# Products with delta u from diagonals on TensorE, and nine states weighted in place on VectorE

## The chip, the cores and the metric

The kernel runs on one core of a Trainium2 chip. The metric is the device time of one launch in microseconds (us); lower is better.

## The reference

The model is one selective-scan (Mamba-like) block over a 16x16 image in four directions, then banded attention and a mixture of experts. The change touches only the scan. For each direction k and each of 16 states n (64 "states" in all), over 512 tokens and 128 channels:

```python
def step(h, inp):
    dt, bt, ct, ut = inp
    h = jnp.exp(dt[..., None] * A) * h + (dt * ut)[..., None] * bt[:, None, :]
    return (h, jnp.einsum('bdn,bn->bd', h, ct))
```

So a state needs a decay (exp), an input to the scan (delta u times the row B_n), the scan itself, and a weighting of its result by the row C_n, summed over the states.

## The kernel before

Channels lie on 128 partitions and the 2 x 256 tokens along the free dimension, so each state is a handful of 128x512 instructions. ScalarE makes the decay, VectorE scans, GpSimd multiplies the result by a row of C that a DMA has broadcast to all partitions (`cr`, 256 KB a state), and TensorE sums the weighted results in PSUM (it transposes them on the way). The scan's input comes into one of four PSUM banks in one of three ways: TensorE spreads the row of B and VectorE multiplies it by delta u (12 states of the first direction); a DMA broadcasts the row of B and VectorE multiplies it (17 states, `FED`); or ScalarE scales delta u by token and TensorE transposes it (35 states, `SCALED`). Bank n % 4 can take the input of state n once state n - 4 has been scanned; GpSimd works behind VectorE, and the sum on TensorE lags five states. SyncE issues the row loads in the order of the states, six rows ahead of the weighting. After the 64 states come attention and experts, which the change doesn't touch.

Of the kernel before, what the change touches and what calls it, by code (L numbers as in the profile page):

```python
# [12 lines left out]
T = B * L  # L13
# [30 lines left out]
TIMES_AT = [8, N + 2, 2 * N + 2]  # L44
PROJECT_AT = [4, 11]
TURN_AT = [2, N - 2, N + 12, 2 * N + 12]
SPREAD_AT = [N - 1, 2 * N - 1, 3 * N - 1]
STORE_AT = [8, N + 2]
FED = [N + j for j in (0, 1, 4, 7, 11, 15)] + [2 * N + j for j in (0, 3, 6, 9, 12, 15)] + [3 * N + j for j in (0, 3, 6, 9, 12)]
SCALED = [11, 12, 14, 15] + [n for n in range(N, K * N) if n not in FED]  # L50
B_ROWS = 4
B_LEAD = 3
# [11 lines left out]
def hybrid_kernel(nc, x_grp, x_chan, x_tok, in_proj, conv_w, conv_b, xproj, dt_wb, a_logs, d_skip,  # L64
                  out_proj, w_qkv, w_router, w_up, w_down, out):
    ctx = ExitStack()
    with ctx:
# [67 lines left out]
        br = sb("br", [D, B_ROWS, T])  # L135
        c_rows = nc.dram_tensor("c_rows", (N, T), FP32, kind="Internal").ap()
# [38 lines left out]
        ysb = sb("ysb", [P, T])  # L175

# [29 lines left out]
        left_ready, last_weighted = sem("left_ready"), sem("last_weighted")  # L206
# [19 lines left out]
        b_row_in = [sem(f"b_row_in{i}") for i in range(B_ROWS)]  # L226
        du_spread = sem("du_spread")
# [27 lines left out]
        def row_slot(n):  # L255
            return n % ROWS
# [5 lines left out]
        def turned_through(n):  # L262

            return n + 1 - sum(m <= n for m in FED)

        def used_through(n):

            return n + 1 - sum(m <= n for m in SCALED)

        def b_slot(n):  # L270
            return FED.index(n) % B_ROWS

# [37 lines left out]
        BANKS_DU = (None, 5, 4, 2)  # L310
# [11 lines left out]
        def _(sp):  # L322
# [42 lines left out]
            def row_of(n, c):  # L365
                k, j = n // N, n % N
                if k == 0:
                    return c_rows[j:j + 1]
                at = (2 * c + k % 2) * N + j
                return bc_rows[k // 2, at:at + 1]  # L370

            def load_b(n):
                i = FED.index(n)
                if i >= B_ROWS:
                    sp.wait_ge(b_used, used_through(FED[i - B_ROWS]))
                sp.dma_start(br[:, i % B_ROWS], row_of(n, 0).broadcast_to([P, T])).then_inc(b_row_in[i % B_ROWS], 16)

            sp.wait_ge(rows_kept, 1)
            sp.dma_start(c_rows, cb[N:2 * N]).then_inc(rows_out, 16)
            sp.wait_ge(rows_out, 16)  # L380
            for n in range(K * N):
                if n in STORE_AT:
                    store_rows(STORE_AT.index(n))
                if n >= ROWS:
                    sp.wait_ge(weighted, n - ROWS + 1)
                sp.dma_start(cr[:, row_slot(n)], row_of(n, 1).broadcast_to([P, T])).then_inc(row_in[row_slot(n)], 16)
                if n + B_LEAD in (N, 2 * N):
                    sp.wait_ge(rows_out, 16 * ((n + B_LEAD) // N + 1))
                if n + B_LEAD in FED:
                    load_b(n + B_LEAD)  # L390
# [27 lines left out]
        def _(pool):  # L418
# [48 lines left out]
            def body(k, i):  # L467
                for q in range(BODY):
                    n = k * N + BODY * i + q
                    if n == K * N - 1:  # L470
                        break
                    wait(pool, scanned, n + 1)
                    pool.wait_ge(row_in[row_slot(n)], row_loads(n))
                    wait(pool, summed, n - BODY + 1)
                    nc.gpsimd.tensor_tensor(hc[:, q], hs[:, q], cr[:, row_slot(n)], ALU.mult).then_inc(weighted, 1)  # L475
                    if n in TIMES_AT:
                        times_u(k + 1)
# [22 lines left out]
        def _(act):  # L500
# [40 lines left out]
            def scale_state(n):  # L541

                j, k = SCALED.index(n), n // N
                act.wait_ge(bt_kept, 1 + k // 2)
                if k:
                    act.wait_ge(dut_ready, k + 1)
                else:
                    act.wait_ge(dut_kept, 1)
                if j >= SCALED_SLOTS:
                    act.wait_ge(b_ready, turned_through(SCALED[j - SCALED_SLOTS]))  # L550
                for t in range(NT):
                    by_token = ps[:, BANKS_TURN[k], t * P:(t + 1) * P] if k else du_tok[:, t, :]
                    last = nc.scalar.activation(scaled[:, j % SCALED_SLOTS, t, :], by_token, ACT.Copy,  # L553
                                                scale=b_tok[:, t, k // 2, k % 2 * N + n % N:k % 2 * N + n % N + 1])
                last.then_inc(scaled_ready, 1)
# [7 lines left out]
            def body(k, i):  # L563
# [4 lines left out]
                for q in range(BODY):  # L568
# [9 lines left out]
                    if n == 2:  # L578
                        act.wait_ge(flip_ready, 1)
                        nc.scalar.activation(of_odd(a_log[:], 1), of_odd(ps[:, BANK_Y, 0:K * N], 1), ACT.Copy).then_inc(odd_kept, 1)  # L580
                        nc.scalar.activation(b_dt[:, 1::2], ps[:, BANK_Y, K * N + 1:K * N + K:2], ACT.Copy).then_inc(odd_kept, 1)
                        keep_b(0)
                    elif n == 4:
                        act.wait_ge(dut_ready, 1)
                        nc.scalar.activation(du_tok[:].rearrange("p t d -> p (t d)"), ps[:, BANKS_TURN[0], :],
                                             ACT.Copy).then_inc(dut_kept, 1)
                    elif n == 10:
                        keep_b(1)
# [76 lines left out]
        def _(dve):  # L665
# [72 lines left out]
            def times_b(n):  # L738
                k, q = n // N, n % BODY
                if n in SCALED:  # L740
                    return
                if n % N == 0:
                    if k:
                        dve.wait_ge(du_spread, k)
                    else:
                        dve.wait_ge(du_ready, 1)
                if n in FED:
                    dve.wait_ge(b_row_in[b_slot(n)], 16 * (FED.index(n) // B_ROWS + 1))
                    dve.wait_ge(scanned, n - BODY + 1)
                    nc.vector.tensor_tensor(driven(q), br[:, b_slot(n)], ps[:, BANKS_DU[k], :], ALU.mult).then_inc(b_used, 1)  # L750
                else:
                    dve.wait_ge(b_ready, n + 1)
                    nc.vector.tensor_tensor(driven(q), driven(q), du[:, 0, :], ALU.mult).then_inc(b_used, 1)  # L753

            def scan(n):
                q = n % BODY
                dve.wait_ge(da_ready, n + 1)
                if n in SCALED:
                    dve.wait_ge(b_ready, turned_through(n))
                else:  # L760
                    dve.wait_ge(b_used, used_through(n))
                wait(dve, weighted, n - BODY + 1)
                nc.vector.tensor_tensor_scan(hs[:, q, :], da[:, n % AHEAD].rearrange("p b l -> p (b l)"),  # L763
                                             driven(q), 0.0, ALU.mult, ALU.add).then_inc(scanned, 1)

            def body(k, i):

                for q in range(BODY):
                    n = k * N + BODY * i + q
                    if n in (0, BODY):  # L770
                        times_b(n)
                    if n + 1 != BODY and n and n + 1 < K * N:
                        times_b(n + 1)
                    scan(n)
                    if n == 0:
                        times_b(1)

# [14 lines left out]
            dve.wait_ge(scanned, K * N)  # L792
            dve.wait_ge(row_in[row_slot(K * N - 1)], row_loads(K * N - 1))
            dve.wait_ge(summed, K * N - BODY)
            nc.vector.tensor_tensor(hc[:, BODY - 1], hs[:, BODY - 1], cr[:, row_slot(K * N - 1)], ALU.mult).then_inc(last_weighted, 1)
# [154 lines left out]
        def _(pe):  # L950
# [74 lines left out]
            def sum_state(q, n):  # L1025

                last_state = n == K * N - 1
                if last_state:
                    pe.wait_ge(last_weighted, 1)
                else:  # L1030
                    pe.wait_ge(weighted, n + 1)
# [27 lines left out]
            def spread_du(k):  # L1059
                nc.tensor.matmul(ps[:, BANKS_DU[k], :], ident[:], du[:, k % 2, :], start=True, stop=True).then_inc(du_spread, 1)  # L1060
# [5 lines left out]
            def body(k, i):  # L1066
                for q in range(BODY):
                    n = k * N + BODY * i + q
                    if n >= BODY:
                        wait(pe, scanned, n - BODY + 1)  # L1070
                        if n in SCALED:
                            turn_scaled(n)
                        elif n not in FED:
                            spread_b(k, n)
# [9 lines left out]
                    if n in TURN_AT:  # L1084
# [7 lines left out]
                        else:  # L1092
                            pe.wait_ge(b_used, used_through(2 * N - 1))
# [9 lines left out]
                    elif n in SPREAD_AT:  # L1103
                        spread_du(1 + SPREAD_AT.index(n))
# [16 lines left out]
            def transpose_qk():  # L1121
                pe.wait_ge(b_used, used_through(3 * N - 1))
# [230 lines left out]
```

## Time and profile before

| | |
|---|---|
| time, median of 3 | 193.86 us (193.7 to 193.92) |
| time of the profiled execution | 192.66 us |
| its span | 190.9 us |
| PE, DVE, ACT, POOL busy | 166.9, 150.7, 132.1, 97.3 us |
| first and last weighting in the chain of waits | 24.2 us, 107.2 us |
| share of GpSimd's weighting in the chain | 23% of the span |
| DMA | 29.06 MB, 24,029 packets |

The span is what the profiler recorded between the first and the last instruction; the time of a run is a little longer. The 64 states take from about 18 to 107 us. An engine's busy time counts all the kernel; PE is TensorE, DVE VectorE, ACT ScalarE, POOL GpSimd, SP SyncE.

### The profile page before, as it was taken

What the parts mean: (1) busy time and instruction counts of PE and PEld (TensorE: products, weight loads), DVE (VectorE), ACT (ScalarE), POOL (GpSimd) and SP (SyncE); (2) the same over time, 40 slices, a digit from 0 to 9 for tenths busy, and PEclk for the clock granted to TensorE, in tenths of its full rate; (3) what the DMA queues carried; (4) which work ended last, traced back from release to release, by engine and by line L of the source; (5) the groups of instructions that cost most, each with busy time, mean ns of one, the idle gap of its engine ahead of it and who ended that gap; (6) DMA issues with size and microseconds to landing.
All of it is one profiled execution on the core that took longest, in us unless ns stands there. A gap on an engine that the chain in (4) does not pass through costs nothing.

```text
span 190.9 us, 2997 instructions
## 1 busy us (share of the span) xinstructions
PE 166.9 (87%) x905; PEld 93.9 (49%) x907; DVE 150.7 (79%) x253; ACT 132.1 (69%) x300; POOL 97.3 (51%) x100
## 2 busy tenths in 40 slices
PE   7899997888678886886796799989999999999993
PEld 2344647565456664665565567655333333343332
DVE  6486999999999999999999765846777706888503
ACT  3639999999999999999998015556736606666200
POOL 6427189999999999999999400000000315000000
PEclk9999999999999999999999789999999999999998
DMA  4793487689869997889887897000000452000000
GB/s 140 161 217 75 128 270 237 197 279 277 286 206 277 298 298 244 231 323 310 259 275 204 196 207 122 0 0 0 2 3 3 133 109 71 19 3 0 0 0 27
DMA packets 24029, 29.06 MB, mean 152 GB/s; under 512 B 8217, under 2 KB 12798, under 8 KB 24014
## 3 DMA queue, kind: packets, MB, share of 16 engines
q1 hardware_dynamic: 23694, 28.72, 52.7%
q10 hardware_dynamic: 320, 0.16, 0.3%
q8 instruction: 7, 0.11, 0.3%
q14 instruction: 8, 0.07, 0.2%
HBM read 28.43 MB, written 0.44 MB: 151 GB/s over the span
## 4 chain that ended last, share of the span: by engine, by line
PE 40%; POOL 25%; DMA 17%; issue 8%; DVE 4%; ACT 3%; SPq 2%; POOLq 0%; DVEq 0%; ACTq 0%
POOL rings L475 23%; PE ps L1254 18%; PE ps L1274 10%; DMA cr<-bc_rows 8%; DMA cr<-c_rows 7%; DMA w_conv<-conv_w_dram 2%; PE ps L954 2%; POOL du L465 2%; PE ps L994 1%; PE ps L1034 1%; DMA c_rows<-cb 1%; ACT si L650 1%; ACT L558 1%; PE ps L1310 1%; PE ps L1171 1%
## 5 line engine op out<-in xcount | busy, mean ns | idle before, releaser
L475 POOL TENSOR_TENSOR rings<-rings,cr 128x512 f32<-128x512 f32 x63 | 78.0, 1294 | 5.8 <-DMA cr<-c_rows 5.0
L763 DVE TENSOR_TENSOR_SCAN rings<-rings,ps 128x512 f32<-128x512 f32 x64 | 73.8, 1203 | 0.1
L1034 PE MATMUL ps<-ident,rings 128*128 128x128 f32 x256 | 40.9, 284 | 15.8 <-POOL rings L475 12.5
L572 ACT ACTIVATE rings<-delta,a_neg 128x510 f32<-128x510 f32 x64 | 50.2, 874 | 0.0
L1034 PEld LDWEIGHTS ps<-ident,rings 128*128 128x128 f32 x256 | 28.5, 142 | 28.8 <-POOL rings L475 15.0
L650 ACT ACTIVATE si<-ps 128x512 f32<-128x512 f32 (+1 forms) x44 | 26.3, 597 | 23.0 <-PE ps L1254 23.0
L1254 PE MATMUL ps<-fd,wup 64*128 64x512 f32 (+1 forms) x136 | 40.3, 600 | 0.8 <-DVE fd L869 0.5
L553 ACT ACTIVATE scaled<-ps,b_tok 128x128 f32<-128x128 f32 x124 | 40.8, 564 | 0.0
L927 DVE TENSOR_TENSOR rings<-ps,si 128x512 f32<-128x512 f32 (+1 forms) x31 | 21.2, 689 | 13.5 <-ACT si L650 13.2
L497 POOL TENSOR_TENSOR fdg<-fd,gb 64x512 f32<-64x512 f32 x4 | 5.0, 1272 | 50.1 <-DMA gb<-g_rows 50.1
L1254 PEld LDWEIGHTS ps<-fd,wup 64*128 64x128 f32 (+1 forms) x136 | 15.7, 182 | 22.9 <-DVE rings L927 12.2
L1042 PE MATMUL ps<-ident,scaled 128*128 128x128 f32 x140 | 22.0, 280 | 1.9 <-DVE rings L763 1.5
L1042 PEld LDWEIGHTS ps<-ident,scaled 128*128 128x128 f32 x140 | 15.5, 141 | 6.1 <-DVE rings L763 4.9
L1254 PE MATMUL ps<-fdg,wup 64*128 64x512 f32 (+1 forms) x40 | 18.3, 602 | 0.0
L1274 PE MATMUL ps<-rings,wdn 128*64 128x512 f32 x64 | 15.2, 597 | 0.0
L954 PE MATMUL ps<-warm 128*128 128x512 bf16 x32 | 10.2, 458 | 1.5 <-DVE warm L674 1.2
L750 DVE TENSOR_TENSOR ps<-br,ps 128x512 f32<-128x512 f32 x17 | 11.5, 676 | 0.0
L1274 PEld LDWEIGHTS ps<-rings,wdn 128*64 128x64 f32 x64 | 4.6, 136 | 10.2 <-issue 7.7
L927 DVE TENSOR_TENSOR cr<-ps,si 128x512 f32<-128x512 f32 (+1 forms) x11 | 7.5, 689 | 1.7 <-ACT si L650 1.6
L753 DVE TENSOR_TENSOR ps<-ps,du 128x512 f32<-128x512 f32 x12 | 8.0, 679 | 0.0
L942 DVE TENSOR_TENSOR ysb<-ps,du 128x128 f32<-128x128 f32 x4 | 0.9, 284 | 7.9 <-PE ps L1284 7.9
L622 ACT ACTIVATE sd<-mv,eps 128x4 f32<-128x4 f32 x1 | 0.3, 297 | 9.3 <-DVE mv L816 9.3
(220 smaller groups left out, 183.2 us busy)
## 6 DMA issues: line engine op xcount, KB each, us to landing
cr<-bc_rows SPq DMA_DIRECT2D x48, 256.0 KB, 4.3
br<-bc_rows SPq DMA_DIRECT2D x17, 256.0 KB, 4.7
cr<-c_rows SPq DMA_DIRECT2D x16, 256.0 KB, 4.2
wup<-w_up_dram SPq DMA_DIRECT2D x8, 341.0 KB, 5.2
wdn<-w_down_dram SPq DMA_DIRECT2D x4, 160.0 KB
wdn<-w_down_dram SPq DMA_DIRECT2D x4, 128.0 KB
gb<-g_rows SPq DMA_DIRECT2D x4, 128.0 KB, 4.8
delta<-g_rows SPq DMA_DIRECT2D x4, 128.0 KB, 4.0
```

Source lines behind the costliest of these rows:

```text
L475: nc.gpsimd.tensor_tensor(hc[:, q], hs[:, q], cr[:, row_slot(n)], ALU.mult).then_inc(weighted, 1)
L553: last = nc.scalar.activation(scaled[:, j % SCALED_SLOTS, t, :], by_token, ACT.Copy, scale=b_tok[:, t, k // 2, k % 2 * N + n % N:k % 2 * N ...
L572: nc.scalar.activation(da[:, n % AHEAD, :, 1:L], delta[:, k, :].rearrange("p (b l) -> p b l", b=B)[:, :, 1:L], ACT.Exp, scale=a_neg[:, k * ...
L650: nc.scalar.activation(si[0:rows, S % 2, :], ps[0:rows, BANK_H + 2 * (S % 3), :], ACT.Silu).then_inc(silu_ready, 1)
L750: nc.vector.tensor_tensor(driven(q), br[:, b_slot(n)], ps[:, BANKS_DU[k], :], ALU.mult).then_inc(b_used, 1)
L763: nc.vector.tensor_tensor_scan(hs[:, q, :], da[:, n % AHEAD].rearrange("p b l -> p (b l)"), driven(q), 0.0, ALU.mult, ALU.add).then_inc(sc ...
L927: nc.vector.tensor_tensor(gated(S)[0:rows], linear, si[0:rows, S % 2, :], ALU.mult).then_inc(glu_ready, 1)
L954: nc.tensor.matmul(ps[:, bank, :], warm[:, 0:P], warm[:], start=True, stop=True)
L1034: last = nc.tensor.matmul(by_token[:, ::-1] if n // N % 2 else by_token, hc[:, q % BODY, t * P:(t + 1) * P], ident[:], start=False, stop=l ...
L1042: last = nc.tensor.transpose(driven(n % BODY)[:, t * P:(t + 1) * P], scaled[:, j % SCALED_SLOTS, t, :], ident[:])
L1254: last = nc.tensor.matmul(ps[0:rows, BANK_H + 2 * (S % 3) + which, :], weights[:, at:at + rows], tokens, start=True, stop=True)
L1274: last = nc.tensor.matmul(ps[e * C:(e + 1) * C, bank, :], wdn[0:rows, pair, tile, :], gated(STEPS * pair + s)[0:rows], start=first, stop=j ...
```

## The change

The class of states whose row of B was broadcast by DMA and multiplied on VectorE is gone. In its place 27 states (`DIAG`) get their input from TensorE as a true product: delta u by token (kept in SBUF) times a 128x128 diagonal matrix of B values for each of four blocks of tokens. The diagonals are loaded, 256 KB a state, from one of four images in DRAM that were filled with zeros once; before each load, a DMA writes the 512 values of the row of B onto the diagonals of the image, one four-byte element at a time. VectorE multiplies only in the first six states. In nine states (`OWN`, one of them VectorE's already) VectorE scans in place in PSUM and also does the weighting in place of GpSimd. ScalarE scales 31 states instead of 35, and keeps delta u by token for each direction.

```diff
-TIMES_AT = [8, N + 2, 2 * N + 2]
+TIMES_AT = [6, N + 2, 2 * N + 2]
 PROJECT_AT = [4, 11]
-TURN_AT = [2, N - 2, N + 12, 2 * N + 12]
-SPREAD_AT = [N - 1, 2 * N - 1, 3 * N - 1]
+TURN_AT = [2, 10, N + 12, 2 * N + 12]
+KEEP_TOK_AT = [4, N - 3, 2 * N - 3, 3 * N - 3]
 STORE_AT = [8, N + 2]
-FED = [N + j for j in (0, 1, 4, 7, 11, 15)] + [2 * N + j for j in (0, 3, 6, 9, 12, 15)] + [3 * N + j for j in (0, 3, 6, 9, 12)]
-SCALED = [11, 12, 14, 15] + [n for n in range(N, K * N) if n not in FED]
-B_ROWS = 4
-B_LEAD = 3
+BY_VECTOR = list(range(6))
+DIAG = [6, 7, 8, 9, 10, 13] + [k * N + j for k in range(1, K) for j in (0, 3, 5, 7, 10, 12, 14)]
+SCALED = [n for n in range(K * N) if n not in BY_VECTOR and n not in DIAG]
+OWN = [9, 14, N + 4, N + 11, 2 * N + 4, 2 * N + 11, 3 * N + 4, 3 * N + 11, K * N - 1]
+DIAG_SLOTS = 4
+IMAGE_LEAD = 6
+DIAG_LEAD = 3
...
-        br = sb("br", [D, B_ROWS, T])
-        c_rows = nc.dram_tensor("c_rows", (N, T), FP32, kind="Internal").ap()
+        dg = sb("dg", [P, DIAG_SLOTS, NT, P])
+        images = nc.dram_tensor("images", (DIAG_SLOTS, P, NT * P), FP32, kind="Internal").ap()
+        c_rows = nc.dram_tensor("c_rows", (2 * N, T), FP32, kind="Internal").ap()
...
-            def load_b(n):
-                i = FED.index(n)
-                if i >= B_ROWS:
-                    sp.wait_ge(b_used, used_through(FED[i - B_ROWS]))
-                sp.dma_start(br[:, i % B_ROWS], row_of(n, 0).broadcast_to([P, T])).then_inc(b_row_in[i % B_ROWS], 16)
+            sp.wait_ge(pool_step, 21)
+            for i in range(DIAG_SLOTS):
+                sp.dma_start(images[i], pr[:, 0:2, :].rearrange("p t l -> p (t l)")).then_inc(images_zero, 16)
+
+            def load_image(n):
+                i = DIAG.index(n)
+                if i >= DIAG_SLOTS:
+                    sp.wait_ge(diag_in[i % DIAG_SLOTS], 16 * (i // DIAG_SLOTS))
+                at = images[i % DIAG_SLOTS]
+                diagonal = bass.AP(tensor=at.tensor, offset=at.offset, ap=[[NT * P + 1, P], [P, NT], [1, 1]])
+                sp.dma_start(diagonal, row_of(n, 0).rearrange("o (t p) -> p t o", t=NT),
+                             allow_slow_non_contiguous=True).then_inc(image_in[i % DIAG_SLOTS], 16)
+
+            def load_diag(n):
+                i = DIAG.index(n)
+                if i >= DIAG_SLOTS:
+                    sp.wait_ge(b_ready, DIAG[i - DIAG_SLOTS] + 1)
+                sp.wait_ge(image_in[i % DIAG_SLOTS], 16 * (i // DIAG_SLOTS + 1))
+                sp.dma_start(dg[:, i % DIAG_SLOTS].rearrange("p t c -> p (t c)"),
+                             images[i % DIAG_SLOTS]).then_inc(diag_in[i % DIAG_SLOTS], 16)
 
             sp.wait_ge(rows_kept, 1)
-            sp.dma_start(c_rows, cb[N:2 * N]).then_inc(rows_out, 16)
+            sp.dma_start(c_rows, cb[0:2 * N]).then_inc(rows_out, 16)
             sp.wait_ge(rows_out, 16)
+            sp.wait_ge(images_zero, 16 * DIAG_SLOTS)
             for n in range(K * N):
+                if n + IMAGE_LEAD in (N, 2 * N):
+                    sp.wait_ge(rows_out, 16 * ((n + IMAGE_LEAD) // N + 1))
+                if n + IMAGE_LEAD in DIAG:
+                    load_image(n + IMAGE_LEAD)
                 if n in STORE_AT:
                     store_rows(STORE_AT.index(n))
                 if n >= ROWS:
-                    sp.wait_ge(weighted, n - ROWS + 1)
+                    wait_weighted(sp, n - ROWS)
                 sp.dma_start(cr[:, row_slot(n)], row_of(n, 1).broadcast_to([P, T])).then_inc(row_in[row_slot(n)], 16)
-                if n + B_LEAD in (N, 2 * N):
-                    sp.wait_ge(rows_out, 16 * ((n + B_LEAD) // N + 1))
-                if n + B_LEAD in FED:
-                    load_b(n + B_LEAD)
+                if n + DIAG_LEAD in DIAG:
+                    load_diag(n + DIAG_LEAD)
...
-                    if n == K * N - 1:
-                        break
-                    wait(pool, scanned, n + 1)
-                    pool.wait_ge(row_in[row_slot(n)], row_loads(n))
-                    wait(pool, summed, n - BODY + 1)
-                    nc.gpsimd.tensor_tensor(hc[:, q], hs[:, q], cr[:, row_slot(n)], ALU.mult).then_inc(weighted, 1)
+                    if n not in OWN:
+                        wait(pool, scanned, n + 1)
+                        pool.wait_ge(row_in[row_slot(n)], row_loads(n))
+                        wait(pool, summed, n - BODY + 1)
+                        nc.gpsimd.tensor_tensor(hc[:, q], hs[:, q], cr[:, row_slot(n)], ALU.mult).then_inc(weighted, 1)
...
-                    elif n == 4:
-                        act.wait_ge(dut_ready, 1)
-                        nc.scalar.activation(du_tok[:].rearrange("p t d -> p (t d)"), ps[:, BANKS_TURN[0], :],
+                    elif n in KEEP_TOK_AT:
+                        j = KEEP_TOK_AT.index(n)
+                        act.wait_ge(dut_ready, j + 1)
+                        if j >= 2:
+                            act.wait_ge(b_ready, (j - 1) * N)
+                        nc.scalar.activation(du_toks[j % 2].rearrange("p t d -> p (t d)"), ps[:, BANKS_TURN[j], :],
                                              ACT.Copy).then_inc(dut_kept, 1)
...
             def times_b(n):
-                k, q = n // N, n % BODY
-                if n in SCALED:
+                q = n % BODY
+                if n not in BY_VECTOR:
                     return
-                if n % N == 0:
-                    if k:
-                        dve.wait_ge(du_spread, k)
-                    else:
-                        dve.wait_ge(du_ready, 1)
-                if n in FED:
-                    dve.wait_ge(b_row_in[b_slot(n)], 16 * (FED.index(n) // B_ROWS + 1))
-                    dve.wait_ge(scanned, n - BODY + 1)
-                    nc.vector.tensor_tensor(driven(q), br[:, b_slot(n)], ps[:, BANKS_DU[k], :], ALU.mult).then_inc(b_used, 1)
-                else:
-                    dve.wait_ge(b_ready, n + 1)
-                    nc.vector.tensor_tensor(driven(q), driven(q), du[:, 0, :], ALU.mult).then_inc(b_used, 1)
+                if n == 0:
+                    dve.wait_ge(du_ready, 1)
+                dve.wait_ge(b_ready, n + 1)
+                nc.vector.tensor_tensor(driven(q), driven(q), du[:, 0, :], ALU.mult).then_inc(b_used, 1)
 
             def scan(n):
                 q = n % BODY
                 dve.wait_ge(da_ready, n + 1)
-                if n in SCALED:
-                    dve.wait_ge(b_ready, turned_through(n))
+                if n in BY_VECTOR:
+                    dve.wait_ge(b_used, used_through(n))
                 else:
-                    dve.wait_ge(b_used, used_through(n))
-                wait(dve, weighted, n - BODY + 1)
-                nc.vector.tensor_tensor_scan(hs[:, q, :], da[:, n % AHEAD].rearrange("p b l -> p (b l)"),
+                    dve.wait_ge(b_ready, n + 1)
+                wait(dve, weighted, pooled_through(n - BODY))
+                nc.vector.tensor_tensor_scan(driven(q) if n in OWN else hs[:, q, :],
+                                             da[:, n % AHEAD].rearrange("p b l -> p (b l)"),
                                              driven(q), 0.0, ALU.mult, ALU.add).then_inc(scanned, 1)
+
+            def weigh(n):
+                q = n % BODY
+                dve.wait_ge(scanned, n + 1)
+                dve.wait_ge(row_in[row_slot(n)], row_loads(n))
+                dve.wait_ge(summed, n - BODY + 1)
+                nc.vector.tensor_tensor(hc[:, q], driven(q), cr[:, row_slot(n)], ALU.mult).then_inc(own_weighted, 1)
...
+                    if n - 1 in OWN:
+                        weigh(n - 1)
...
-            def spread_du(k):
-                nc.tensor.matmul(ps[:, BANKS_DU[k], :], ident[:], du[:, k % 2, :], start=True, stop=True).then_inc(du_spread, 1)
+            def times_diag(n):
+                i, k = DIAG.index(n), n // N
+                pe.wait_ge(diag_in[i % DIAG_SLOTS], 16 * (i // DIAG_SLOTS + 1))
+                pe.wait_ge(dut_kept, k + 1)
+                for t in range(NT):
+                    last = nc.tensor.matmul(driven(n % BODY)[:, t * P:(t + 1) * P], du_toks[k % 2][:, t, :],
+                                            dg[:, i % DIAG_SLOTS, t, :], start=True, stop=True)
+                last.then_inc(b_ready, 1)
...
-                        wait(pe, scanned, n - BODY + 1)
+                        if n - BODY in OWN:
+                            pe.wait_ge(own_weighted, own_through(n - BODY))
+                        else:
+                            pe.wait_ge(scanned, n - BODY + 1)
                         if n in SCALED:
                             turn_scaled(n)
-                        elif n not in FED:
+                        elif n in DIAG:
+                            times_diag(n)
+                        else:
                             spread_b(k, n)
```

## Rows read from the trace of the kernel before

**Rows 1.** Costliest groups: line engine op, names, count | busy, mean | idle before, releaser
```profile
L475 POOL TENSOR_TENSOR rings<-rings,cr 128x512 f32<-128x512 f32 x63 | 78.0, 1294 | 5.8 <-DMA cr<-c_rows 5.0
L763 DVE TENSOR_TENSOR_SCAN rings<-rings,ps 128x512 f32<-128x512 f32 x64 | 73.8, 1203 | 0.1
...
L750 DVE TENSOR_TENSOR ps<-br,ps 128x512 f32<-128x512 f32 x17 | 11.5, 676 | 0.0
```

**Rows 2.** Windows in the 64 states: busy of each engine, clock, DMA share, GB/s
```profile
60.00:70.00 10.00, 7.68 (x51) 5.39 (x50) 10.00 (x12) 10.00 (x32) 10.00 (x9) 1.00 0.95 303
...
80.00:90.00 10.00, 8.23 (x56) 5.78 (x54) 10.00 (x11) 10.00 (x33) 10.00 (x9) 1.00 0.89 308
```

**Rows 3.** DMA view, windows 85:100 and 112:118 us: packets, MB, share of 16 engines
```profile
q1 hardware_dynamic: 2319, 4.22, 87.1%
...
DMA packets 1782, 1.11 MB, mean 185 GB/s; under 512 B 1653, under 2 KB 1653, under 8 KB 1781
...
q1 hardware_dynamic: 1781, 1.09, 103.1%
```

More of the change, by code:

```diff
@@ L175, in hybrid_kernel @@
         ysb = sb("ysb", [P, T])
+        du_toks = (du_tok[:], ysb[:].rearrange("p (t d) -> p t d", t=NT))
         res = sb("res", [P, NT, C])
@@ L205, in hybrid_kernel @@
             sem(n) for n in ("xpT_ready", "xpT_kept", "comb_ready", "comb_kept"))
-        left_ready, last_weighted = sem("left_ready"), sem("last_weighted")
+        left_ready, own_weighted = sem("left_ready"), sem("own_weighted")
         da_zero = sem("da_zero")
@@ L225, in hybrid_kernel @@
         row_in = [sem(f"row_in{i}") for i in range(ROWS)]
-        b_row_in = [sem(f"b_row_in{i}") for i in range(B_ROWS)]
-        du_spread = sem("du_spread")
+        diag_in = [sem(f"diag_in{i}") for i in range(DIAG_SLOTS)]
+        image_in = [sem(f"image_in{i}") for i in range(DIAG_SLOTS)]
+        images_zero = sem("images_zero")
         y_ready, ytok_kept, yT_ready, yg_ready, op_ready = (
@@ L260, in row_loads, with own_through, pooled_through, wait_weighted @@
             return 16 * (n // ROWS + 1)
-        def turned_through(n):
-            return n + 1 - sum(m <= n for m in FED)
         def used_through(n):
-            return n + 1 - sum(m <= n for m in SCALED)
-        def b_slot(n):
-            return FED.index(n) % B_ROWS
+            return sum(m <= n for m in BY_VECTOR)
+        def own_through(n):
+            return sum(m <= n for m in OWN)
+        def pooled_through(n):
+            return n + 1 - own_through(n)
+        def wait_weighted(eng, n):
+            if n in OWN:
+                eng.wait_ge(own_weighted, own_through(n))
+            else:
+                eng.wait_ge(weighted, pooled_through(n))
         def gated(S):
@@ L309, in hybrid_kernel @@
         BANKS_TURN = (2, 4, 2, 5)
-        BANKS_DU = (None, 5, 4, 2)
         BANK_QK = 4
@@ L367, in row_of @@
                 if k == 0:
-                    return c_rows[j:j + 1]
+                    return c_rows[c * N + j:c * N + j + 1]
                 at = (2 * c + k % 2) * N + j
                 return bc_rows[k // 2, at:at + 1]
-            def load_b(n):
-                i = FED.index(n)
-                if i >= B_ROWS:
-                    sp.wait_ge(b_used, used_through(FED[i - B_ROWS]))
-                sp.dma_start(br[:, i % B_ROWS], row_of(n, 0).broadcast_to([P, T])).then_inc(b_row_in[i % B_ROWS], 16)
+            sp.wait_ge(pool_step, 21)
[16 more added lines that the diff above has]
+                             images[i % DIAG_SLOTS]).then_inc(diag_in[i % DIAG_SLOTS], 16)
             sp.wait_ge(rows_kept, 1)
-            sp.dma_start(c_rows, cb[N:2 * N]).then_inc(rows_out, 16)
+            sp.dma_start(c_rows, cb[0:2 * N]).then_inc(rows_out, 16)
             sp.wait_ge(rows_out, 16)
+            sp.wait_ge(images_zero, 16 * DIAG_SLOTS)
             for n in range(K * N):
+                if n + IMAGE_LEAD in (N, 2 * N):
+                    sp.wait_ge(rows_out, 16 * ((n + IMAGE_LEAD) // N + 1))
+                if n + IMAGE_LEAD in DIAG:
+                    load_image(n + IMAGE_LEAD)
                 if n in STORE_AT:
@@ L549, in scale_state @@
                 if j >= SCALED_SLOTS:
-                    act.wait_ge(b_ready, turned_through(SCALED[j - SCALED_SLOTS]))
+                    act.wait_ge(b_ready, SCALED[j - SCALED_SLOTS] + 1)
                 for t in range(NT):
@@ L789, in _ @@
             states_loop(body)
[L792 to L795, printed above, removed]
+            weigh(K * N - 1)
             dve.wait_ge(y_ready, 1)
@@ L1027, in sum_state @@
                 last_state = n == K * N - 1
[L1028 to L1031, printed above, removed]
+                wait_weighted(pe, n)
                 for t in range(NT):
@@ L1069, in body @@
                     if n >= BODY:
-                        wait(pe, scanned, n - BODY + 1)
+                        if n - BODY in OWN:
+                            pe.wait_ge(own_weighted, own_through(n - BODY))
+                        else:
+                            pe.wait_ge(scanned, n - BODY + 1)
                         if n in SCALED:
                             turn_scaled(n)
-                        elif n not in FED:
+                        elif n in DIAG:
+                            times_diag(n)
+                        else:
                             spread_b(k, n)
@@ L1091, in body @@
                             pe.wait_ge(rows_kept, 3)
-                        else:
-                            pe.wait_ge(b_used, used_through(2 * N - 1))
                         turn_du(j)
@@ L1102, in body @@
                         b_by_token(1)
-                    elif n in SPREAD_AT:
-                        spread_du(1 + SPREAD_AT.index(n))
                     elif n in PROJECT_AT:
@@ L1121, in transpose_qk @@
             def transpose_qk():
-                pe.wait_ge(b_used, used_through(3 * N - 1))
+                pe.wait_ge(dut_kept, 2)
                 pe.wait_ge(qkv_in, 32)
```

## The prediction

> Where the change acts, from 24 to 107 us, GpSimd weights one state after another at 1.29 us each, and VectorE is just as full: 64 scans of about 1.2 us and 29 multiplications of 0.68 us [rows 1]. All three elementwise engines are busy for 10 of 10 us [rows 2], so about 1.31 us per state is a joint pace, and the phase sets the end of the kernel.
>
> The change takes 23 multiplications from VectorE and gives it eight of GpSimd's weightings: net 15 x 0.68 = 10 us less on VectorE, 8 x 1.29 = 10 us less on GpSimd. ScalarE loses only four of 35 scaled states and gains three copies. TensorE, busy 7.7 to 8.2 us of 10, gains 27 true products, twice the passes of a transpose. On the engines alone the pace could fall to about 1.21 us, some 5 to 6 us off the whole.
>
> But the DMA engines were 0.89 to 0.95 busy already [rows 2]. From 85 to 100 us, 4.22 MB took 87.1% of 15 us, or 0.81 us per 256 KB load. From 112 to 118 us, 1,653 packets of 256 bytes and 0.7 MB of large ones took 6.2 us; with the large ones at that rate, 512 small packets take 1.2 us [rows 3]. After the change a direction of 16 states needs 16 rows and seven diagonals, 23 x 0.81 = 18.6 us, and seven images of 512 four-byte packets, 7 x 1.2 = 8.7 us as an estimate from the small ones: 27 us, against 21 us that it took before. Four-byte packets may cost less than those of 256 bytes; at half, a direction takes 23 us. So I expect three directions to grow by 3 to 4 us each, and the first, where DMA had some room, by about 1 us: 193.9 + 11 = 205 us. Waits of SyncE for an image before it issues the next rows add to the upper side.
>
> The strongest way to the other side: four-byte packets pass nearly for nothing, the transfers fit in 19 us per direction, and the relieved engines set 1.21 us per state: 188.5 us.
>
> I predict 205 us, between 189 and 226 us in 8 of 10 cases; faster by over 0.2% 0.26, within 0.2% 0.04, slower 0.70.

## The result and the profile after

The changed kernel takes 206.84 us (205.78 to 210.15, 4 runs) against 193.89 us: a ratio of 1.067, 95% interval 1.059 to 1.075. Ratios here leave out disturbed executions, which take longer, so a median given beside one may not match it; the table's row with a star comes from one. The profiled execution took 206.65 us, its span is 204.9 us, 14.0 us more than before.

Where the 14.0 us are is read from the starts of the 64 scans in the timelines. The columns are the four directions, from the first scan of one to the first scan of the next, in us; the fourth ends at the start of scan 63, so it covers 15 states and not 16.

| kernel | first | second | third | fourth |
|---|---|---|---|---|
| before | 25.6 | 20.8 | 21.4 | 19.1 |
| changed | 40.3 | 20.0 | 21.0 | 21.1 |
| six images | 33.3 | 19.9 | 21.1 | 19.9 |
| matrices early (first direction) | 25.3 | 20.7 | 20.6 | 20.1 |
| images written in the first direction only | 37.3 | 20.1 | 21.9 | 20.2 |
| diagonals loaded in the first direction only | 36.5 | 19.0 | 19.4 | 19.8 |
| first direction by VectorE again * | 26.8 | 20.4 | 21.6 | 20.7 |

The first direction grew by 14.7 us, the other three together by 0.8 us (62.0 against 61.2). Up to the first scan the two are alike (18.7 and 18.6 us), and from the last scan to the end the changed kernel needs 1.6 us less (83.9 against 85.5). The last five rows are experiments, told below.

The page of the changed kernel, its slices of a fortieth of the span (busy tenths) and then the groups that answer to [rows 1]: line engine op, names, count | busy, mean | idle before.

```profile
DVE  6487952248299999997999696584777752898502
PEclk9999975789699999999999999999999999999999
...
L505 POOL TENSOR_TENSOR rings<-rings,cr 128x512 f32<-128x512 f32 x55 | 68.8, 1275 | 30.3 <-DMA cr<-c_rows 19.0
L788 DVE TENSOR_TENSOR_SCAN rings<-rings,ps 128x512 f32<-128x512 f32 x55 | 64.6, 1208 | 19.9 <-PE ps L1093 14.5
```

Against [rows 1] the group of VectorE's multiplications by a broadcast row is gone and eight of GpSimd's weightings with it, at unchanged prices (1.28 and 1.21 us). New is the idle time: VectorE's scans waited 19.9 us (0.1 before), mostly for TensorE's products with the diagonals (L1093), and GpSimd 30.3 us (5.8 before). The slices show where: VectorE falls to 2 to 4 tenths in slices 7 to 9 and again in slice 11 (31 to 46 and 51 to 56 us), and TensorE's granted clock to 5 to 8 tenths in the same slices.

The windows of the changed kernel, answering [rows 2]: PE, PEld, DVE, ACT, POOL busy, then clock, DMA share, GB/s.

```profile
30.00:40.00 10.00, 6.57 (x27) 5.17 (x28) 2.38 (x3) 5.06 (x9) 4.68 (x4) 0.67 0.67 172
...
60.00:70.00 10.00, 9.30 (x84) 9.09 (x83) 10.00 (x11) 10.00 (x27) 9.87 (x9) 1.00 1.00 268
70.00:80.00 10.00, 8.66 (x75) 8.03 (x74) 9.48 (x9) 6.15 (x19) 7.91 (x8) 1.00 1.04 314
80.00:90.00 10.00, 9.21 (x81) 8.71 (x80) 10.00 (x11) 10.00 (x29) 10.00 (x9) 1.00 1.02 286
```

From 30 to 40 us VectorE worked 2.4 us of 10 and the DMA engines 67%: neither is full. A mean clock of 0.67 lies between the two levels, 1.2 and 2.4 GHz. Later the DMA share is 1.00 and above and TensorE is fuller than before. The three elementwise engines are as full as before from 60 to 70 and from 80 to 90 us, but not in between: from 70 to 80 us ScalarE worked 6.15 us and GpSimd 7.91, where both had 10.00 in the kernel before.

The DMA view of the changed kernel from 60 to 100 us, answering [rows 3]: packets, MB, share of 16 engines.

```profile
DMA packets 13254, 11.56 MB, mean 289 GB/s; under 512 B 7646, under 2 KB 7646, under 8 KB 13250
...
q1 hardware_dynamic: 13250, 11.51, 101.2%
```

Over the kernel 22,697 packets are under 512 bytes, against 8,217: 27 images of 512 elements are 13,824 of the 14,480 more. So an image is one packet per element. The Trainium skill says the same (page "DMA: Bandwidth & Descriptors", section "Rules for kernel authors": a strided last dimension is lowered to one descriptor per element), and the trace agrees. Each such packet has a record of only 9 ns, though.

### The profile page after: what moved, and what is told of

It reads as the page before. It is cut to its first block, busy times and chain, and to the rows that moved or that the text cites. A ratio compares the mean times of both kernels' runs of the same rounds, so it can differ in the third digit from the quotient of the medians.

```text
span 204.9 us, 3389 instructions
## 1 busy us (share of the span) xinstructions
PE 182.0 (89%) x1093; PEld 119.6 (58%) x1095; DVE 144.2 (70%) x238; ACT 130.0 (63%) x287; POOL 88.1 (43%) x92
## 2 busy tenths in 40 slices
DMA packets 40320, 32.86 MB, mean 160 GB/s; under 512 B 22697, under 2 KB 27278, under 8 KB 40302
## 4 chain that ended last, share of the span: by engine, by line
PE 65%; DVE 9%; ACT 8%; issue 8%; DMA 5%; SPq 2%; POOL 1%; DVEq 0%; ACTq 0%; POOLq 0%
PE ps L1290 17%; PE ps L1093 12%; PE ps L1310 9%; PE ps L1063 9%; DVE rings L788 5%; PE ps L1071 5%; ACT scaled L583 3%; ACT rings L602 3%; DMA cr<-c_rows 3%; DMA w_conv<-conv_w_dram 2%; POOL rings L505 1%; PE ps L1026 1%; PE ps L986 1%; PE ps L1048 1%; DMA c_rows<-cb 1%
## 5 line engine op out<-in xcount | busy, mean ns | idle before, releaser
L505 POOL TENSOR_TENSOR rings<-rings,cr 128x512 f32<-128x512 f32 x55 | 68.8, 1275 | 30.3 <-DMA cr<-c_rows 19.0
L788 DVE TENSOR_TENSOR_SCAN rings<-rings,ps 128x512 f32<-128x512 f32 x55 | 64.6, 1208 | 19.9 <-PE ps L1093 14.5
L602 ACT ACTIVATE rings<-delta,a_neg 128x510 f32<-128x510 f32 x64 | 45.8, 791 | 0.0
L1290 PE MATMUL ps<-fd,wup 64*128 64x512 f32 (+1 forms) x136 | 40.3, 600 | 0.8 <-DVE fd L901 0.5
L1063 PEld LDWEIGHTS ps<-ident,rings 128*128 128x128 f32 x256 | 31.5, 147 | 5.6 <-POOL rings L505 4.4
L583 ACT ACTIVATE scaled<-ps,b_tok 128x128 f32<-128x128 f32 x108 | 32.6, 449 | 0.0
L1093 PE MATMUL ps<-dg,du_tok 128*128 128x128 f32 x104 | 17.1, 316 | 9.5 <-issue 5.6
L1093 PEld LDWEIGHTS ps<-dg,du_tok 128*128 128x128 f32 x104 | 15.0, 222 | 11.3 <-issue 6.7
L1093 PE MATMUL ps<-dg,ysb 128*128 128x128 f32 x112 | 15.4, 281 | 3.3 <-issue 2.2
L1093 PEld LDWEIGHTS ps<-dg,ysb 128*128 128x128 f32 x112 | 13.6, 191 | 5.2 <-DVE rings L788 3.2
L788 DVE TENSOR_TENSOR_SCAN ps<-rings,ps 128x512 f32<-128x512 f32 x9 | 10.9, 1208 | 1.8 <-PE ps L1093 1.3
```

What stands on the lines that cost most here:

```text
L602: nc.scalar.activation(da[:, n % AHEAD, :, 1:L], delta[:, k, :].rearrange("p (b l) -> p b l", b=B)[:, :, 1:L], ACT.Exp, scale=a_neg[:, k * ...
L788: nc.vector.tensor_tensor_scan(driven(q) if n in OWN else hs[:, q, :], da[:, n % AHEAD].rearrange("p b l -> p (b l)"), driven(q), 0.0, ALU ...
L1063: last = nc.tensor.matmul(by_token[:, ::-1] if n // N % 2 else by_token, hc[:, q % BODY, t * P:(t + 1) * P], ident[:], start=False, stop=l ...
L1093: last = nc.tensor.matmul(driven(n % BODY)[:, t * P:(t + 1) * P], du_toks[k % 2][:, t, :], dg[:, i % DIAG_SLOTS, t, :], start=True, stop=True)
L1290: last = nc.tensor.matmul(ps[0:rows, BANK_H + 2 * (S % 3) + which, :], weights[:, at:at + rows], tokens, start=True, stop=True)
```

## What held up the first direction

SyncE's issues in the changed kernel, from the timeline: start us, us, engine line op, names. L395 writes a row of B onto an image, L419 loads a row of C, L403 loads a diagonal.

```profile
20.62 0.61 SPq L395 DMA_DIRECT2D images<-c_rows  x1
21.27 0.63 SPq L419 DMA_DIRECT2D cr<-c_rows  x1
...
24.47 0.54 SPq L395 DMA_DIRECT2D images<-c_rows  x1
25.05 0.62 SPq L419 DMA_DIRECT2D cr<-c_rows  x1
25.72 0.43 SPq L403 DMA_DIRECT2D dg<-images  x1
31.05 0.54 SPq L395 DMA_DIRECT2D images<-c_rows  x1
31.64 0.63 SPq L419 DMA_DIRECT2D cr<-c_rows  x1
32.31 0.43 SPq L403 DMA_DIRECT2D dg<-images  x1
```

Its waits from 18 to 56 us (waited for: total us, times, longest), then those of VectorE from 18 to 60 us:

```profile
SPq L395 <- DMA dg<-images: 7.9, 2, 4.9
...
SPq L395 <- DMA bc_rows<-cb: 4.4, 1, 4.4
...
DVE rings L788 <- PE ps L1093: 13.2, 5, 4.8
```

Two things are to be seen. First, the way from a row to a product is two transfers in series: the image of state 6 is issued at 20.62, its load at 25.72, as seven other issues stand between the two, and the load has landed when SyncE goes on at 31.05. The product starts at 31.13 us, 10.5 us after the row was there (20.60): 5.1 us up to the issue of the load and 5.3 us for the load. Before, state 6 needed no transfer for its input. Second, SyncE stands still from 26.15 to 31.05 us: the image of state 10 goes into the slot of state 6, so it must wait until that load has landed, and behind it in order stand the load for state 7 and the rows of C. GpSimd's idle time for rows of C from 18 to 60 us rose from 5.0 to 19.0 us.

A late product also holds up what stands behind it on TensorE. After the product of state 6 comes a projection (L1048) on which ScalarE waits. ScalarE's waits from 18 to 60 us were these, against 0.4 us in the kernel before:

```profile
ACT delta L564 <- PE ps L1048: 7.3, 1, 7.3
ACT b_tok L569 <- PE ps L1077: 5.5, 1, 5.5
```

A reader of the chain of waits alone would suspect TensorE. The changed kernel's chain, by engine and by line (cut at the page's end of line), says so:

```profile
PE 65%; DVE 9%; ACT 8%; issue 8%; DMA 5%; SPq 2%; POOL 1%; DVEq 0%; ACTq 0%; POOLq 0%
PE ps L1290 17%; PE ps L1093 12%; PE ps L1310 9%; PE ps L1063 9%; DVE rings L788 5%; PE ps L1071 5%; ACT scaled L583 3%; ACT rings L602 3%; DMA cr<-c_rows 3%; DMA w_conv<-conv_w_dram 2%; POOL rings L505 1%; PE ps L1026 1%; PE ps L986 1%; PE ps L1048 1%; DMA c_rows<-cb 1%
```

So the theories were: the transfers of the diagonals come too late in the first direction; or TensorE's 27 true products are the cost; or, as in the prediction, the four-byte packets and loads fill the DMA engines in the later directions.

## Experiments

**The first direction by VectorE again.**

```diff
-BY_VECTOR = list(range(6))
-DIAG = [6, 7, 8, 9, 10, 13] + [k * N + j for k in range(1, K) for j in (0, 3, 5, 7, 10, 12, 14)]
+BY_VECTOR = list(range(11)) + [13]
+DIAG = [k * N + j for k in range(1, K) for j in (0, 3, 5, 7, 10, 12, 14)]
```

> The first direction gets back its inputs by VectorE (states 0 to 10 and 13); the other three keep their seven diagonals each, and the nine states weighted on VectorE stay. In the changed kernel the 16 states of the first direction took 40.3 us from scan to scan against 25.6 us before; the other three took 62 us against 61 us. If the loss lies in the first direction alone (its diagonals come too late), that direction falls to 26 to 28 us and the kernel to 192 to 195 us. If the loss lies in what the diagonals cost the DMA engines and TensorE everywhere, as my prediction had it, the kernel stays at 203 us or more.

Measured: 191.95 us (11 runs) beside 192.9 us for the kernel before on the same chip, a ratio of 0.993 (0.988 to 0.998). Its first direction took 26.8 us. With six of the 27 states given back, the whole loss is gone and a gain of under 1% shows. The loss is in the first direction; the prediction's costs in the other three are not there.

**Six images.** Two more images in DRAM; an image waits for the load six diagonals back, not four.

```diff
+IMAGE_SLOTS = 6
...
-                if i >= DIAG_SLOTS:
-                    sp.wait_ge(diag_in[i % DIAG_SLOTS], 16 * (i // DIAG_SLOTS))
-                at = images[i % DIAG_SLOTS]
+                if i >= IMAGE_SLOTS:
+                    before = i - IMAGE_SLOTS
+                    sp.wait_ge(diag_in[before % DIAG_SLOTS], 16 * (before // DIAG_SLOTS + 1))
+                at = images[i % IMAGE_SLOTS]
```

> Six images in DRAM instead of four (one write of zeros each for the two more), all else as changed: no image of the first direction has to wait for the load of an earlier one. Theory one, SyncE held up in order: its two waits for that, 7.9 us together, go, and the kernel loses 3 to 7 us, to 200 to 204 us. Theory two, the products and the lower clock of TensorE set the first direction: no change, 206 to 207.5 us.

Measured: a ratio of 1.033 (1.025 to 1.040) to the kernel before, against 1.067 for the change as it was; 198.57 us in the profiled execution, which is below the 200 to 204 us expected. The first direction took 33.3 us instead of 40.3. The same stretch of SyncE's timeline:

```profile
25.96 0.43 SPq L405 DMA_DIRECT2D dg<-images  x1
26.43 0.54 SPq L397 DMA_DIRECT2D images<-c_rows  x1
27.02 1.60 SPq L421 DMA_DIRECT2D cr<-c_rows  x1
28.66 0.43 SPq L405 DMA_DIRECT2D dg<-images  x1
```

The gap of 4.9 us is gone, and the load of state 7 is issued at 28.66 instead of 32.31 us. TensorE's work is unchanged, so 7 us of the 14.7 belong to the held-up queue. VectorE's waits from 18 to 60 us in this kernel show what is left, 7.3 us for three products, 4.8 of it for the first, which started at 32.31 us, no earlier than the changed kernel's at 31.13. ScalarE still waited 8.2 us for the projection behind it.

```profile
DVE rings L790 <- PE ps L1095: 7.3, 3, 4.8
```

**Six images and an earlier store.**

```diff
-STORE_AT = [8, N + 2]
+STORE_AT = [5, N + 2]
```

> As with six images, and the rows of the next directions are stored in the iteration of state 5 instead of 8, so that SyncE needn't wait 4.4 us for them in the iteration of state 10. Theory one: another 1 to 4 us less than six images alone, 197 to 203 us. Theory two, TensorE: no change. If neither this nor six images alone moves it, the latency of one image and one load behind it is what counts, not the waits that hold up the queue.

Measured: a ratio of 1.031 (1.023 to 1.040), no difference to six images alone, where 1 to 4 us were expected. With six images SyncE waited 3.1 us for the stored rows (4.4 in the changed kernel), with the earlier store not at all: that wait was on no path once the slots were free.

**Matrices early.** TensorE's six products of the first direction stay, their transfers go; four loads of the convolution's weights are issued ahead of the loop.

```diff
+            for i in range(DIAG_SLOTS):
+                sp.dma_start(dg[:, i], conv_w[:, 0:NT, :]).then_inc(early_in, 16)
             sp.wait_ge(rows_kept, 1)
...
-                if n + IMAGE_LEAD in DIAG:
+                if n + IMAGE_LEAD in DIAG and n + IMAGE_LEAD >= N:
...
-                if n + DIAG_LEAD in DIAG:
+                if n + DIAG_LEAD in DIAG and n + DIAG_LEAD >= N:
```

> In the first direction TensorE makes the same six products, but with matrices that are loaded ahead of the loop (blocks of the convolution's weights, so the inputs of these six states are wrong): no image is written and no diagonal loaded for it. The other three directions are as changed. This keeps TensorE's work of the first direction and takes its transfers away. If the transfers, each image and then its load, set the first direction, it falls from 40 us to 26 to 29 us and the kernel to 192 to 195 us. If TensorE's products do, the direction stays at 33 us or more, as with six images, and the kernel above 199 us.

Measured: 193.98 us, a ratio of 1.010 (1.003 to 1.018). The first direction took 25.3 us, the 64 scans 86.7 us from the first start to the last, as before the change (86.8). In the profiled execution the first scan came at 21.7 us instead of 18.7, ahead of anything the products touch. The early loads are not needed to explain that: the kernel with VectorE's multiplications given back, which issues none, also started its scans at 21.7 us, and in both the same six matmuls ahead of the scans (11 to 15 us) took 4.3 us and not 2.8. The window of the first direction (columns as above):

```profile
20.00:45.00 25.00, 25.00 (x175) 19.60 (x174) 22.10 (x24) 23.70 (x51) 19.09 (x17) 1.00 0.74 223
```

All six products are in it, and the granted clock is 1.00. TensorE's work isn't what costs 15 us, and its lower clock in the changed kernel goes with the late transfers: with the same products and no late matrices it stayed at 1.00. In the changed kernel the eight instructions of a state's products took 2.04 us at 31.13 us, after 2.56 us of idling and at a granted clock of 0.50, and 1.13 us at 71.82 us at 1.00.

**Images written in the first direction only.**

```diff
-                sp.wait_ge(image_in[i % DIAG_SLOTS], 16 * (i // DIAG_SLOTS + 1))
+                sp.wait_ge(image_in[i % DIAG_SLOTS], 16 * (min(i, 4 + i % 4 if i % 4 < 2 else i % 4) // DIAG_SLOTS + 1))
...
-                if n + IMAGE_LEAD in DIAG:
+                if n + IMAGE_LEAD in DIAG and n + IMAGE_LEAD < N:
```

> The diagonals of the images are written only in the first direction; in the other three the 21 loads bring old images, so the inputs of those states are those of other rows of B. This prices the four-byte writes. By the 1.2 us per image of my prediction, each of the three directions loses up to 8.7 us of DMA work and falls to the pace of the engines, about 19 us, and the kernel to about 200 us. By the 9 ns that the trace shows for a four-byte packet (0.3 us per image), it loses 2 us of DMA work per direction, and the kernel falls by 1 to 4 us, to 203 to 206 us, all of it outside the first direction, which stays at 40 us.

Measured: 204.86 us (2 runs), a ratio of 1.066 (1.058 to 1.074). The later directions did not move (62.2 us together against 62.0). Its DMA queue from 60 to 100 us:

```profile
q1 hardware_dynamic: 6301, 11.47, 84.9%
```

The share fell from 101.2% to 84.9% at the same megabytes: 16.3% of 16 engines x 40 us is 104 us for 6,949 packets, 15 ns each by shares. By their records in the trace they took 9 ns each; the rest is that the 2 KB packets beside them took 103 ns on average, against 96 without them. So an image costs 0.3 to 0.5 us of DMA time, and even that was on no path. The first direction was 3 us shorter, which the expectation had not: the load of state 13 was issued 25.1 us after the first scan instead of 28.3. SyncE's wait for the stored rows ahead of it was 2.9 us instead of 4.4, and no image of state 16 stood in between. State 13 followed state 12 after 1.3 us instead of 4.5.

**Diagonals loaded in the first direction only.** As the last one, and no loads either.

```diff
-                if n + DIAG_LEAD in DIAG:
+                if n + DIAG_LEAD in DIAG and n + DIAG_LEAD < N:
...
-                pe.wait_ge(diag_in[i % DIAG_SLOTS], 16 * (i // DIAG_SLOTS + 1))
+                pe.wait_ge(diag_in[i % DIAG_SLOTS], 16 * (min(i, 4 + i % 4 if i % 4 < 2 else i % 4) // DIAG_SLOTS + 1))
```

> In the three later directions neither the images are written nor the diagonals loaded; TensorE multiplies with what the first direction left in SBUF, so the inputs of these 21 states are wrong. All of their DMA work is gone, the engines' work is kept. Without the writes alone, the later directions stayed at 20 to 22 us each. If the 256 KB loads (7 x 0.81 = 5.7 us of DMA work a direction) hold them there, they fall to 19 to 19.5 us each, 3 to 5 us less for the kernel; if the engines' own work does, they stay within 0.5 us of 20 to 21 us each and the kernel within 1.5 us of 206. The first direction stays at 37 to 40 us in both.

Measured: 199.93 us (2 runs), a ratio of 1.041 (1.032 to 1.049). The later directions fell to 19.0, 19.4 and 19.8 us, 3.9 us less together. A window of it:

```profile
74.00:93.00 19.00, 18.02 (x159) 17.11 (x158) 18.74 (x19) 19.00 (x54) 18.23 (x15) 1.00 0.66 215
```

16 states in 19 us, with ScalarE busy all 19 and TensorE and VectorE over 18: this is the engines' own pace. The 256 KB loads keep the changed kernel 1 to 1.6 us per direction above it. How they do it was not separated. A full DMA share alone doesn't account for it, as with the images gone the share was 84.9% and the later directions as long as before (62.2 us).

## Why the prediction came out right in total and wrong in its parts

The forecast was 205 us, between 189 and 226, and slower with 0.70; the kernel took 206.84 us. That the total fits is luck. The forecast put 9 to 12 us into the three later directions and 1 us into the first; measured were 0.8 and 14.7 us, and 1.6 us came back after the scans.

The main cause is that in the first direction the inputs of six states now wait for two transfers in series, an image written in DRAM and then its load, issued in order by one queue. That direction grew from 25.6 to 40.3 us, more than the 14.0 us by which the span grew. With the products kept and their matrices loaded ahead, it took 25.3 us; with VectorE's multiplications back in this direction alone the kernel took 191.95 us beside 192.9 us before. Two images more, which keep SyncE from waiting for a slot, gave back 7.0 of the 14.7 us. The remaining 8.0 us (33.3 to 25.3) went when the transfers did. The traces put them down to the time from a row to its product: 10.5 us for the first one, of which the states before it hide only a part, then TensorE's next projection, which stands behind that product and on which ScalarE waited 7.3 us, and a granted clock of 0.50 in parts of the stretch. No run takes these three apart.

Point by point:

- *The engines are relieved and could run at 1.21 us a state, some 5 to 6 us off the whole.* The pace was right in two directions: with the later directions' transfers gone, 16 states took 19.0 and 19.4 us, 1.19 and 1.21 us each, with ScalarE busy nearly all of it. In the last one 15 states took 19.8 us, more than the 19.1 before. So the three directions won 3.1 us (61.2 to 58.1).
- *An image is 512 packets.* Right: 27 images are 13,824 of the 14,480 small packets that came on top. The Trainium skill's rule (page "DMA: Bandwidth & Descriptors", section "Rules for kernel authors") that a strided element is a descriptor of its own gives the same 512 packets an image.
- *Each image costs 1.2 us of DMA time.* This step failed. It was scaled from 6 us in which 1,653 small packets and 0.7 MB of large ones passed; with the large ones taken at the rate of the 2 KB loads, the small ones came out at about 39 ns. By the records of that trace, 1,540 of the 1,653 had 256 bytes and took 30 ns each, and the 128 large ones, of 5,456 bytes, took more than was taken off for them (3.2 us of the 16 engines' time, not 2.2). Four-byte packets took 9 ns by their records and 15 ns by the DMA share, 0.3 to 0.5 us an image. Leaving out 21 of the 27 images left the later directions at 62.2 us against 62.0.
- *The DMA engines need 27 us a direction, so three directions grow by 3 to 4 us each.* This fell with it. At a share of 1.02 over 21 us the engines did 21.4 us of work a direction, and the three directions grew by 0.8 us together. The DMA engines were full, as forecast, but at about the old pace. The loads took back what the relieved engines had won: without loads and images they took 3.9 us less together, without the images alone no less.
- *The first direction grows by about 1 us, as DMA has room there.* This term was mis-sized most: 14.7 us. It counted throughput where latency (the time until a transfer lands) and order counted. The DMA share from 30 to 40 us was only 0.67.
- *Waits of SyncE for an image before it issues the next rows add to the upper side.* Near the mark, but it was another wait, and it stood outside the sum. What held the queue was an image's slot, busy until an earlier load had landed (two waits, 7.9 us), and lifting it gave back 7.0 us. SyncE's waits for an image to be written, 12.1 us in all, were for images of the later directions, which grew by only 0.8 us.
- *The product's passes on TensorE.* Left out of the sum, rightly: they fit into the first direction in 25.3 us.

After the last scan the changed kernel and every variant of it needed 83.9 us, the kernel before 85.5. TensorE's granted clock there was 0.92 before (105 to 126 us) and 1.00 in the changed kernel (121 to 140 us). That the clock is the cause of the 1.6 us was argued from these two windows only and not tested.

## What to carry to other kernels

Price a new transfer twice: by what it takes of the DMA engines, and by the time from its data to its user, with every transfer in series and every wait that the issuing queue holds in order. At the start of this pipeline, where nothing had been fetched ahead, the second one decided, and six multiplications of 0.68 us each, even on a VectorE that was busy all the time, beat a path of two transfers.

A chain of waits that names an engine's instruction 12% of the span may only show who waited last; keep that work and take its inputs' lateness away before blaming it.

## What the runs showed of the hardware

Four-byte packets from DRAM to DRAM were much cheaper than the forecast had them: 9 ns by their records (15 ns by share). In the kernel before, packets of 256 bytes took 18 ns on average from 18 to 107 us and 30 ns from 112 to 118 us, beside larger ones, and the 2 KB packets of the loads took 100 ns on average from 85 to 100 us (103 ns in the changed kernel from 60 to 100 us). But an image of 2 KB in all took a median of 5.0 us from issue to landing from 55 to 100 us, as long as a load of 256 KB (5.1 us): with the DMA engines full, the size said nothing about when a transfer landed.
